# A fused stencil and pooling kernel: constants built ahead of the first tile, and a branch flag that no matrix product waits for

### What does this kernel compute?

```python
lap_x = yp_x[:, :, :-2] - 2*y + yp_x[:, :, 2:]     # along the 512, reflected
lap_y = yp_y[:, :-2, :] - 2*y + yp_y[:, 2:, :]     # along the 2048, reflected
x = x + zX*lap_x + zY*lap_y + zR*y*(1 - y)         # zX, zY, zR: one number per batch
scores = tanh(x @ W1 + b1) @ v                     # W1 (512, 128)
mask = l <= j if type == 0, l >= j if type == 1, else l != j   # a type per batch
p = softmax(where(mask, scores[l], -1e30))         # over l, for each row j
x = x + (p @ x) / count(mask)
```

### What was edited?

Seven things are done. (1) POOL builds `triC` and `maskT` behind its selects, and DVE builds `onesC` and `cnt` ahead of z; `masks` is gone, and `s_msk` is raised once by each. (2) The warm products read a zeroed tile that DVE writes first, and do not wait for the identity; four instead of six stand ahead of the spread of z, then five and five and five instead of eight, four and four. (3) The loads of v, b1 and the types are issued by ACT's queue instead of SP's. (4) `total` and `tall` lie in bank 0 of `U`; the first scores no longer wait for the biases and the decision. (5) `flags` is split: `decision`, in four instructions (and a copy) that read PSUM, stands behind `biases`; all else, now `types`, runs in the general branch alone. `vabs` takes one input from PSUM. (6) `tridiagonal(1)` stands inside `first_pair`, behind the neighbours' sum, `tridiagonal(2)` behind the factors of group 2, and `evict(1)` comes before `biases`. (7) In group 0 ACT scales pair 4, takes the tanh, and then squares pair 4.

```diff
-WARM = 6
+WARM = 4
-        zall, col, total, tall = sps[:, 256:262], sps[:, 262:264], sps[:, 264:265], sps[:, 266:268]
+        zall, col, total, tall = sps[:, 256:262], sps[:, 262:264], U[:, 0, 0:1], U[:, 0, 1:3]
...
@@ sync: load(0), load(1), W1
-            sp.dma_start(rows[:, 0, :], v.rearrange("(o a) -> o a", o=1)).then_inc(s_rows, 16)
-            sp.dma_start(rows[:, 1, :], b1.rearrange("(o a) -> o a", o=1)).then_inc(s_rows, 16)
-            sp.dma_start(ti[:, :], itok.rearrange("(o n) -> o n", o=1)).then_inc(s_ti, 16)
@@ scalar: behind the loads of z
+            act.dma_start(rows[:, 0, :], v.rearrange("(o a) -> o a", o=1)).then_inc(s_rows, 16)
+            act.dma_start(rows[:, 1, :], b1.rearrange("(o a) -> o a", o=1)).then_inc(s_rows, 16)
+            act.dma_start(ti[:, :], itok.rearrange("(o n) -> o n", o=1)).then_inc(s_ti, 16)
@@ scalar: the groups
             for k in range(KG):
-                pair(2 * k + 4)
-                if k == KG - 1:
-                    keep_x1T(LAST)
-                tanh(k)
+                if k == 0:
+                    x_scaled(4)
+                    tanh(0)
+                    x_squared(4)
+                    square_scaled(4)
+                else:
+                    pair(2 * k + 4)
+                    if k == KG - 1:
+                        keep_x1T(LAST)
+                    tanh(k)
@@ gpsimd: behind the two memsets, ahead of the identity
+            link(pool.memset(scl[:, 0:1], 1.0))
+            link(pool.affine_select(out=scl[:, 0:1], in_=scl[:, 0:1], compare_op=ALU.is_ge, fill=0.0, base=R,
+                                    pattern=[[0, 1]], channel_multiplier=-1))
+            link(pool.memset(scl[0:1, 0:1], 0.0))
+            link(pool.iota(cnti[:, 0:FULL], pattern=[[R, FULL]], base=0, channel_multiplier=1))
+            link(pool.iota(cnti[:, FULL:FULL + 2], pattern=[[-HALF, 2]], base=FULL * R, channel_multiplier=1))
+            pool.nop().then_inc(s_pat, 1)
...
@@ gpsimd: behind the selects of maskT (scl, cnti and cnt are no longer built there)
+            link(pool.memset(maskT[0:HALF, 1, HALF:P], 0.0))
+            link(pool.tensor_copy(triC[:, :, :], maskT[:, :, :]))
+            link(pool.memset(triC[0:1, :, 1:P], 0.0))
+            link(pool.memset(triC[HALF:HALF + 1, 1, HALF + 1:P], 0.0))
+            link(pool.tensor_copy(maskT[:, 0, 0:1], scl[:, 0:1]))
+            link(pool.memset(maskT[0:1, 0, 0:1], 1.0))
+            pool.nop().then_inc(s_msk, 1)
@@ vector: settings
+                vec.memset(outs[:, 0, 0:P], 0.0).then_inc(s_zero, 1)
...
-            def masks():
                 dve.wait_ge(s_pat, 1)
...
                 for q, (a, b) in enumerate(((1, P), (1, HALF), (HALF + 1, P))):
                     link(vec.tensor_copy(onesC[:, q, a:b], scl[:, 0:1].to_broadcast([P, b - a])))
-                vec.nop().then_inc(s_msk, 1)
+                link(vec.tensor_copy(cnt[:, :], cnti[:, :]))
+                link(vec.tensor_copy(cnt[HALF:P, FULL:FULL + 1], cnt[HALF:P, FULL + 1:FULL + 2]))
+                vec.memset(cnt[0:1, :], 1.0).then_inc(s_msk, 1)
@@ vector: first_pair, behind L585
+                tridiagonal(1)
@@ vector: columns
-                vec.scalar_tensor_tensor(out=vabs[:, :], in0=vb[:, 0:1], scalar=-1.0, in1=vb[:, 0:1],
+                vec.scalar_tensor_tensor(out=vabs[:, :], in0=col[:, 0:1], scalar=-1.0, in1=vb[:, 0:1],
@@ vector: biases (no wait for s_msk), decision, types
-                    vec.tensor_scalar(bia[:, q:q + 1], scl[:, q:q + 1], total, -1.0, ALU.mult, ALU.mult).then_inc(s_bia, 1)
+                    vec.tensor_scalar(bia[:, q:q + 1], total, scl[:, q:q + 1], -1.0, ALU.mult, ALU.mult).then_inc(s_bia, 1)
+            def decision():
+                vec.tensor_copy(tf[:, :], tall).then_inc(s_tok, 1)
+                link(vec.tensor_scalar(f[:, 0:1], tall[:, 0:1], 0.0, None, ALU.is_equal))
+                link(vec.tensor_scalar(f[:, 1:2], tall[:, 1:2], 0.0, f[:, 0:1], ALU.is_equal, ALU.mult))
+                vec.tensor_scalar(fasti[:, :], total, V_MAX, f[:, 1:2], ALU.is_le, ALU.mult).then_inc(s_fast, 1)
+            def types():
+                dve.wait_ge(s_tok, 1)
...
@@ vector: the order
             tridiagonal(0)
-            tridiagonal(1)
             first_pair()
             columns()
             tokens()
-            masks()
+            evict(1)
             biases()
-            evict(1)
+            decision()
             evict(2)
             first_carries()
-            flags()
-            tridiagonal(2)
...
                 factors(k)
+                if k == 2:
+                    tridiagonal(2)
...
                 ending()
+                types()
                 for n in range(NB):
                     general(n)
@@ tensor: scores
-                else:
-                    pe.wait_ge(s_bia, 2)
-                    pe.wait_ge(s_fast, 1)
@@ tensor: warm and the start
-                    mm(hps[:, 0:P], one[:, 0:1].to_broadcast([P, P]), ident[:, :], start=True, stop=True)
+                    mm(hps[:, 0:P], one[:, 0:1].to_broadcast([P, P]), outs[:, 0, 0:P], start=True, stop=True)
-            pe.wait_ge(s_con, 1)
+            pe.wait_ge(s_zero, 1)
...
-            warm(8)
+            warm(5)
             stencil(0)
...
-            warm(4)
+            warm(5)
             stencil(1)
...
-            warm(4)
+            warm(5)
             for i in (2, 3):
                 turn(i)
```

More of the change, by code:

```diff
@@ L89, in build @@
         cbase = sb("cbase", [P, NB])
-        fast = sb("fast", [P, NB])
+        f = sb("f", [P, 2])
         fasti = sb("fasti", [P, 1], i32)
@@ L129, in build @@
         s_tf = sem("s_tf")
+        s_tok = sem("s_tok")
         s_set = sem("s_set")
         s_z = sem("s_z")
-        s_cnt = sem("s_cnt")
+        s_zero = sem("s_zero")
         s_one = sem("s_one")
@@ L361, in weights @@
                 if k == 0:
-                    act.wait_ge(s_msk, 1)
+                    act.wait_ge(s_msk, 2)
                 for m in range(GB):
@@ L479, in _ @@
             pool.nop().then_inc(s_con, 1)
-            pool.wait_ge(s_set, 4)
+            pool.wait_ge(s_set, 3)
             for q in range(2):
@@ L535, in settings @@
                 vec.memset(maskT[:, :, :], 1.0).then_inc(s_set, 1)
-                vec.memset(scl[:, 0:1], 1.0).then_inc(s_set, 1)
                 link(vec.memset(scl[:, 1:2], 0.0))
@@ L613, in biases @@
                 dve.wait_ge(s_v1, 1)
-                dve.wait_ge(s_msk, 1)
                 for q in range(2):
-                    vec.tensor_scalar(bia[:, q:q + 1], scl[:, q:q + 1], total, -1.0, ALU.mult, ALU.mult).then_inc(s_bia, 1)
-            def flags():
-                link(vec.tensor_copy(tf[:, :], tall))
+                    vec.tensor_scalar(bia[:, q:q + 1], total, scl[:, q:q + 1], -1.0, ALU.mult, ALU.mult).then_inc(s_bia, 1)
[6 more added lines that the diff above has]
+                dve.wait_ge(s_tok, 1)
                 link(vec.tensor_scalar(t[:, 0, :], tf[:, :], 0.0, None, ALU.is_equal))
@@ L630, in flags @@
                                               op0=ALU.mult, op1=ALU.add))
-                link(vec.tensor_scalar(fast[:, :], t[:, 0, :], 0.0, None, ALU.mult))
-                link(vec.tensor_scalar(fast[:, :], fast[:, :], total, V_MAX, ALU.add, ALU.is_le))
-                link(vec.tensor_tensor(fast[:, :], fast[:, :], t[:, 0, :], ALU.mult))
-                link(vec.tensor_tensor(fast[:, 0:1], fast[:, 0:1], fast[:, 1:2], ALU.mult))
-                vec.tensor_copy(fasti[:, :], fast[:, 0:1]).then_inc(s_fast, 1)
             def first_carries():
@@ L893, in lengths @@
                 pe.wait_ge(s_e, KG + 1 if k == KG - 1 else k + 1)
-                pe.wait_ge(s_msk, 1)
+                pe.wait_ge(s_msk, 2)
                 pe.wait_ge(s_cs, 2 * k + 2)
```

2 lines of the change are left out of this document (removed).

### What does the profiler show before the change?

The page is one execution under the profiler, slowest core; times in us unless marked ns, Lnnn a source line. Parts: engine busy times, 40 slices in busy tenths (PEclk is TensorE's granted clock), DMA queues, the critical chain, the costliest instruction groups (busy, mean ns, idle before and its releaser), DMA issues.

```text
span 145.9 us, 1832 instructions
## 1 busy us (share of the span) xinstructions
PE 125.6 (86%) x494; PEld 74.7 (51%) x494; DVE 87.4 (60%) x158; ACT 90.5 (62%) x140; POOL 74.0 (51%) x82
## 2 busy tenths in 40 slices
PE   2999519970099999999999999999999999999970
PEld 2967416440095456547455754565474557565510
DVE  3279980899942155908563773659085637908871
ACT  4099507996029589849947993897499144423340
POOL 5247920999611966755795577567558401001000
PEclk9999955998557999999999999999999999999997
DMA  3973400403000434634562564442204302322554
GB/s 95 290 262 124 164 0 7 144 26 117 0 0 0 146 125 159 188 101 144 157 243 40 204 210 147 137 151 90 92 4 140 118 28 74 120 95 71 191 183 160
DMA packets 9828, 17.31 MB, mean 119 GB/s; under 512 B 1042, under 2 KB 1556, under 8 KB 9816
## 3 DMA queue, kind: packets, MB, share of 16 engines
q1 hardware_dynamic: 9810, 17.18, 36.4%
q10 hardware_dynamic: 6, 0.00, 0.0%
HBM read 8.79 MB, written 8.39 MB: 118 GB/s over the span
## 4 chain that ended last, share of the span: by engine, by line
PE 78%; DVE 17%; issue 1%; POOL 1%; ACT 0%; POOLq 0%; DVEq 0%
PE xps L847 18%; PE U L915 18%; PE hps L865 17%; PE tps L855 10%; PE sps L884 5%; PE hps L920 4%; DVE allow L625 3%; DVE X L598 2%; DVE cslope L627 2%; DVE triC L549 1%; DVE onesC L556 1%; PE xps L915 1%; PE sps L897 1%; DVE t L622 1%; DVE t L620 1%
## 5 line engine op out<-in xcount | busy, mean ns | idle before, releaser
L598 DVE TENSOR_TENSOR X<-xps,lr 128x1024 f32<-128x1024 f32 (+1 forms) x16 | 19.0, 1190 | 39.1 <-PE xps L847 39.1
L468 POOL TENSOR_TENSOR lr<-lr,sq 128x1024 f32<-128x1024 f32 (+1 forms) x16 | 36.5, 2283 | 10.5 <-ACT sq L320 9.0
L847 PE MATMUL xps<-xin,tri 128*128 128x512 f32 x66 | 32.9, 620 | 0.0
L461 POOL TENSOR_TENSOR lr<-xs 128x1020 f32<-128x1020 f32 (+1 forms) x16 | 29.3, 1834 | 0.0
L865 PE MATMUL hps<-x1T,W1s 128*128 128x512 f32 x64 | 29.3, 600 | 0.0
L915 PE MATMUL U<-X,M 128*128 128x512 f32 x60 | 28.6, 596 | 0.0
L328 ACT ACTIVATE x1T<-tps 128x512 f32<-128x512 f32 x33 | 18.2, 594 | 12.7 <-PE tps L855 12.6
L855 PE MATMUL tps<-ident,X 128*128 128x128 f32 x132 | 19.3, 293 | 4.8 <-DVE X L598 4.8
L648 DVE COPY X<-U 1x512 f32<-1x512 f32 x28 | 18.8, 672 | 7.5 <-PE U L915 7.5
L677 DVE SCALAR_TENSOR_TENSOR outs<-U,fac,X 128x512 f32<-128x512 f32 x30 | 21.9, 731 | 0.7 <-ACT X L375 0.6
L855 PEld LDWEIGHTS tps<-ident,X 128*128 128x128 f32 x132 | 16.8, 155 | 9.2 <-DVE X L598 5.0
(11 more groups left out here) (111 smaller groups left out, 93.4 us busy)
## 6 DMA issues: line engine op xcount, KB each, us to landing
out<-outs SPq DMA_DIRECT2D x32, 252.0 KB
xin<-in_x SPq DMA_DIRECT2D x30, 256.0 KB, 2.9
xin<-in_x SPq DMA_DIRECT2D x2, 252.0 KB
W1s<-in_L_cond_W SPq DMA_DIRECT2D x1, 256.0 KB, 4.5
xin<-in_x SPq DMA_DIRECT2D x2, 66.0 KB
out<-outs SPq DMA_DIRECT2D x2, 64.0 KB
xin<-in_x SPq DMA_DIRECT2D x6, 2.0 KB
zrow<-in_condB_zX ACTq DMA_DIRECT2D x1, 0.0 KB
```

The lines of the kernel that those rows point to most:

```text
L461: pool.tensor_tensor(to[:, :, 1:D - 1], src[:, :, 0:D - 2], src[:, :, 2:D], ALU.add).then_inc(s_lr, 1)
L468: pool.tensor_tensor(to, to, sq[:, p % 3, 0:w, :], ALU.add).then_inc(s_loc, 1)
L598: vec.tensor_tensor(X1[:, 2 * p:2 * p + w, :], xps[:, 0:w, :], lr[:, p % 3, 0:w, :], ALU.add).then_inc(s_ev, 1)
L847: last = mm(xps[:, h, :], tri[:, n, :], xin[:, p % XS, h, :], start=True, stop=True)
```

### How long did it take before?

| what | value |
|---|---|
| median of 3 runs | 148.71 us (148.37 to 148.75) |
| the profiled execution | 147.63 us, of it 145.9 us span from the first to the last instruction |
| busy share of the span | PE 86%, ACT 62%, DVE 60%, POOL 51% |
| DMA | 17.31 MB, mean 119 GB/s |
| mean granted clock of PE | 0.936 of 2.4 GHz |

### Did it help?

Change in run time: -7.9%.

The changed kernel takes 136.64 us (median of 4 runs, 136.08 to 137.36) against 148.54 us before; the ratio is 0.9206, with a 95% interval of 0.9149 to 0.9264. The profiled execution took 137.36 us with a span of 135.6.

A forecast was written before the change was run, and what follows sets the result against it. TensorE was taken to set the pace from the second W1 product, which would start 11.2 us earlier; less 1.75 us for the clock, this gave 9.45 us less and a median of 139.3 us, range 136.2 to 141.9.

The forecast's parts named there:

- Bound and main path: Whole run: TensorE alone sets the pace from the second W1 product; before it, the start-up chain runs through VectorE.
- First x: Start: z spread earlier, bounds 0 to 2 us; POOL's chain gains 0.74 at most by pair 1's landing, 0.7 taken.
- tridiagonal(1) and evict(1): Inside first_pair: tridiagonal(1) waits for POOL until 10.6, pair 0 ready at 13.8; evict(1) from 16.2 instead of 20.24.
- tokens(): Ahead of evict(1): the two-number cast waits for POOL's next L461, to 16.15; without that wait 1.1 us less.
- rival 1: No wait for POOL at tridiagonal(1) and the cast; ACT's first copy 2 us earlier; 137.3 us; chance 0.22.
- What is late next: Ahead of the first lengths: PE idles 4.2 us for POOL's sums; second W1 product at 35.6, gain 11.2 us.
- The clock: In PE's 4.2 us idle time the clock falls again; price 1.75 us, half of the slow time.
- Rival 4: ACT and POOL bound every group, lengths(k) waiting for sums(k) in each of seven; 149.8 us; chance 0.03.
- Rival 3: The clock falls in the start-up already: 1.75 us more and no 0.7 gain from z; 141.7 us; chance 0.12.
- Rival 5: Scores come early, but the group behind them starts where it did, limited by ACT or POOL; 148.7 us; chance 0.02.

The follow-up runs named there:

- e3: The changed kernel with the general branch's flags computed in VectorE's start-up again, behind first_carries; 140.66 us.
- e6: The changed kernel with triC, maskT and onesC finished on VectorE again, between tokens and evict(1); median 143.9 us.
- e1: The changed kernel with the first scores again waiting for the biases and the decision; 137.27 us.
- e2: The kernel before, with only the first scores' waits for biases and decision taken away and the totals moved to U; 148.1 us, ratio 0.9994.
- e10: The changed kernel with a VectorE memset of 1024 columns (1.05 us) ahead of tridiagonal(1) in first_pair; 137.03 us.
- e13: The changed kernel with the decision's comparisons reading the types' copy in SBUF instead of PSUM; 136.94 us.
- e4: The changed kernel with ten products of constants on TensorE ahead of the first lengths product; 134.64 us.
- e5: The changed kernel with GpSimd's running sums of group 0 taken ahead of add_square(5); 132.89 us.
- e12: The changed kernel with the old products of constants: waiting for the identity, six ahead of the spread of z, then eight, four and four; 137.01 us.

### Why was the prediction right, and where it was off?

**Bound and main path.** Right: from the second W1 product on TensorE sets the pace, before and after (13.34 us a group), so the gain is read from where that product starts. Right too: both stalls were VectorE's queue, full of tiny instructions that waited for GpSimd. Runs e3 and e6 put the two sets back one at a time and lose 4.0 us and 3.6 us or more; read at the start of the second W1 product, free of what the clock does in it, they lose 6.1 and 6.7 (0.3 of each is a later landing of x), nearly all of the 13.1 that the change gained. e1 and e2 show that the wait for the flag by itself is worth nothing. The prediction's sum already had evict(3) without the flags ahead of it; that the flags leave the queue, and not that the scores are free, is what pays, it had not said.

**First x: mis-sized.** The prediction let DVE be free at 5.2 "at the latest" and took that. It was free at 4.12, and z was there at 3.9 (2.3 us behind the issue of its last load). The cap by the landing of pair 1 held: 7.41 against the forecast 7.33 for the second scaling. That it agrees to a tenth is luck: in ten other executions with this start the landing put the second scaling at 7.52 to 8.31. And the first scaling came at 5.74, 0.6 us earlier than the 6.3 that a gain of 0.7 gives.

**tridiagonal(1) and evict(1): the step that failed.** The forecast let tridiagonal(1) wait for GpSimd until 10.6, so that the first pair is late, the cast meets GpSimd's next L461 until 16.15, and evict(1) starts at 16.2. In the profiled execution tridiagonal(1) ran at 8.34, because it follows the first scaling, which had gained 1.3 us, while GpSimd's instruction follows the second, which was held by x and had gained 0.7. e10, e3 and e13 show that the wait is real when the two meet. But there the late cast was done with the end of add_square(1), in 0.31 to 0.65 us, and evict(1) started 6.8 to 7.0 us behind the second scaling, against 6.8 in the changed kernel. So the mechanism of the wait was right, and its price of 2 us was wrong: 0.45 us at the sums.

**tokens(): the wait right, the price wrong.** The cast waited 1.77 us, but for add_square(1), which evict(1) needs too. The Trainium skill, page "SBUF — State Buffer", section "Who interferes with whom", says that a cast can take the shared port pair and that the order of issue decides who blocks. The trace agrees on the first, with 1.77 us for the cast. On the second it is weak: GpSimd's L468, which started while the last instruction of tridiagonal(1) still had 0.22 us to run, took 1.96 us instead of 1.89, and so lost 0.07. These two steps, with the early z, made ACT's first copy of pair 1 start at 16.68 instead of the forecast 19.05, and so nearly all of rival 1 came true (137.3), by another way than rival 1 said.

**What is late next.** Right in kind and place: PE waited for POOL's sums ahead of the first lengths, 3.1 us by the waits (forecast 4.2), with the chain through add_square(5) as written out. The other 1.1 us of the 4.2 are the wait for ACT's transposed copy, which the forecast had put at nothing without a reason; it cost nothing here, because TensorE would only have waited longer for the sums. From ACT's first copy to the second W1 product the forecast had 16.5 us; it took 17.0 (16.68 to 33.69). By its own 4.5 us a pair, add_square(5) would end at 34.74 and not at 34.55, which is 0.2 of the difference.

**The clock.** The fall was forecast and came, with 2.86 us instead of 1.75 in the profiled execution: TensorE took up work at 32.7 and the clock was back at 39.3, 6.6 us of slow work, where the term assumed the 3.5 of the first restart of before. By e4 the fall costs 2.0 us in the median. The shown sum is then 13.1 - 2.86 = 10.3 us for the profiled pair. The medians differ by 11.9 because the profiled execution of before lay 0.9 below its median and the one of after 0.7 above. So the number came close partly by luck: the second W1 product was 1.9 us earlier than forecast and the clock 1.1 us dearer, which leaves 0.8 of the 2.7 us; the rest is where the two profiled executions lay in the spread of the runs.

**The other rivals.** Rival 4 (ACT and POOL as the bound of every group) did not come: no wait ahead of lengths() in later groups. (Its sum is written as 140.3 + 9.5; its own terms give 139.3 + 10.5, the same 149.8.) Rival 3 did not come: the clock stayed at 2.4 GHz until 32.5. Rival 5 did not come: the second W1 product moved by 13.1 us.

### What carries over to other kernels?

A wait named by the profile tells which queue is late, not that the wait is the cost: look what else stands behind the same queue before you take it away. Tiny VectorE instructions on data in SBUF can each last as long as the GpSimd instruction beside them, so build constants before GpSimd's long work begins, and leave out what only a rare branch reads. When a stall goes, the next late thing is often only an order: moving 0.5 us of sums, a cast and a few copies ahead was worth another 6 to 7 us here. And where a load's landing moves the start, count from the first instruction behind it: the traces then show steps of 0.45 us that medians spread over 1 to 3 us can't.

### What did the runs show of the hardware that was not expected?

The granted clock fell to 1.2 GHz after very different pauses. In the changed kernel it fell 2.9 us behind the last product, in the wait for the sums. In e5, e10 and e12 it fell 0.2 to 0.8 us after TensorE had come out of the wait of 1.1 us for the transposed copy and was at work again; in the changed kernel it did not fall there. The return came 6.8 us after the fall in the changed kernel, although PE was busy from 32.7 on, and 3.4 us after it in these three. The Trainium skill, page "TensorE: Matmul & The Clock Gate", section "What's actually happening", says that the moment of the change varies between runs of one kernel. The four runs of the changed kernel agree, with mean clocks of 0.971 to 0.980 and times that follow them.

A dip costs only what lies on TensorE's path. In e10 and e12 it came ahead of the wait for the sums, and TensorE still waited 1.4 us for them, so the dip delayed nothing; in e12 that hid a start 1.6 us later.
